# Seven block products instead of eight for the first two slices of the down projection in 27 of 36 groups, with gate and up weights streamed slice by slice

**Profiler page.** One profiled execution on the slowest core, in us unless ns is written; L12 is line 12 of the kernel. 1 busy time (PEld: TensorE's weight loads), 2 busy tenths in 40 slices (PEclk: granted clock), 3 DMA queues, 4 the chain that ended last, 5 costly groups with the idle time before them and its releaser, 6 DMA issues.

```text
span 2178.1 us, 27766 instructions
## 1 busy us (share of the span) xinstructions
PE 2167.4 (100%) x9528; PEld 1790.1 (82%) x9528; DVE 1450.9 (67%) x2373; ACT 1185.4 (54%) x2190; POOL 0.2 (0%) x4
## 2 busy tenths in 40 slices
PE   9999999999999999999999999999999999999999
PEld 7888888888888888888888888888888888888887
DVE  8887657666667666665676567665666566765557
ACT  6656555554555555555555555555555555545454
POOL 0000000000000000000000000000000000000000
PEclk9999999999999999999999999999999999999999
DMA  5444932574355724484356634483257435572200
GB/s 215 170 185 159 372 127 108 193 291 172 147 193 185 295 91 166 151 297 164 139 193 235 239 132 173 160 316 127 100 193 291 172 147 192 194 281 89 97 30 39
DMA packets 65789, 393.21 MB, mean 181 GB/s; under 512 B 7472, under 2 KB 7472, under 8 KB 52784
## 3 DMA queue, kind: packets, MB, share of 16 engines
q1 hardware_dynamic: 65504, 390.92, 48.0%
q10 hardware_dynamic: 144, 0.52, 0.1%
HBM read 263.49 MB, written 130.02 MB: 181 GB/s over the span
## 4 chain that ended last, share of the span: by engine, by line
PE 96%; DMA 1%; DVE 1%; ACT 1%; issue 0%; DVEq 0%; ACTq 0%
PE gu_ps L328 20%; PE gu_ps L330 20%; PE gu_ps L329 20%; PE down_ps L337 12%; PE down_ps L339 12%; PE down_ps L338 12%; DMA w_scratch<-split 1%; ACT xop L437 0%; DMA stage<-w 0%; DVE w_lo L508 0%; ACT gu_ps L467 0%; ACT h L501 0%; DVE h_lo L508 0%; DVE u L584 0%; DVE h L626 0%
## 5 line engine op out<-in xcount | busy, mean ns | idle before, releaser
L328 PE MATMUL gu_ps<-xop,w_hi 128*128 128x512 f32 x2016 | 786.9, 390 | 4.2 <-ACT gu_ps L467 1.6
L329 PE MATMUL gu_ps<-xop,w_lo 128*128 128x512 f32 x2016 | 785.4, 390 | 0.0
L330 PE MATMUL gu_ps<-xop,w_hi 128*128 128x512 f32 x2016 | 785.4, 390 | 0.0
L612 DVE TENSOR_TENSOR u<-p_sb,gu_ps 128x512 f32<-128x512 f32 x288 | 198.1, 688 | 646.2 <-PE gu_ps L330 645.5
L501 ACT ACTIVATE h<-gu_ps 128x512 f32<-128x512 f32 x288 | 172.3, 598 | 539.9 <-PE gu_ps L330 539.9
L328 PEld LDWEIGHTS gu_ps<-xop,w_hi 128*128 128x128 f32 x2016 | 378.6, 188 | 88.3 <-ACT gu_ps L467 4.5
L337 PE MATMUL down_ps<-h_hi,w_hi 128*128 128x512 f32 x1152 | 449.0, 390 | 1.4 <-DVE work L595 0.7
L339 PE MATMUL down_ps<-h_lo,w_hi 128*128 128x512 f32 x1152 | 448.8, 390 | 0.0
L338 PE MATMUL down_ps<-h_hi,w_lo 128*128 128x512 f32 x1152 | 448.8, 390 | 0.0
L330 PEld LDWEIGHTS gu_ps<-xop,w_hi 128*128 128x128 f32 x2016 | 378.6, 188 | 78.4
L329 PEld LDWEIGHTS gu_ps<-xop,w_lo 128*128 128x128 f32 x2016 | 378.7, 188 | 77.5
(11 more groups left out here) (34 smaller groups left out, 528.5 us busy)
## 6 DMA issues: line engine op xcount, KB each, us to landing
xop<-x_scratch SPq DMA_DIRECT2D x32, 3584.0 KB, 14.0
w_scratch<-split SPq DMA_DIRECT2D x128, 576.0 KB, 4.6
w_hi<-w_scratch SPq DMA_DIRECT2D x64, 576.0 KB, 6.9
w_lo<-w_scratch SPq DMA_DIRECT2D x64, 576.0 KB, 8.6
acc_scratch<-out_acc SPq DMA_DIRECT2D x32, 1024.0 KB, 6.6
out_acc<-acc_scratch SPq DMA_DIRECT2D x32, 1024.0 KB
stage<-w SPq DMA_DIRECT2D x72, 384.0 KB, 3.6
x_scratch<-xop SPq DMA_DIRECT2D x4, 3584.0 KB, 13.6
```

The costliest lines, as they stand in the source:

```text
L328: nc.tensor.matmul(out, w_hi[:, s, c], xop[:, x, b, 0], start=first, stop=False, skip_group_check=True)
L329: nc.tensor.matmul(out, w_lo[:, s, c], xop[:, x, b, 0], start=False, stop=False, skip_group_check=True)
L330: return nc.tensor.matmul(out, w_hi[:, s, c], xop[:, x, b, 1], start=False, stop=True, skip_group_check=True)
L612: nc.vector.tensor_tensor(u2[:, n % 2], p7_sb[:], gu_ps[:, BY, :], ALU.add).then_inc(u2_done, 1)
```

**Starting point.**

| | before |
|---|---|
| median of 3 runs | 2179.39 us |
| profiled execution, its own time | 2179.86 us |
| span of its trace | 2178.1 us |
| TensorE matmuls | 9528, busy 2167.4 us |
| VectorE busy | 1450.9 us (67%) |
| ScalarE busy | 1185.4 us (54%) |
| DMA, mean over the span | 181 GB/s |
| granted TensorE clock | 1.000 |

**Reference program.**

```python
g = jnp.einsum('bsd,edf->ebsf', h, Wg)
u = jnp.einsum('bsd,edf->ebsf', h, Wu)
expert_outs = jnp.einsum('ebsf,efd->ebsd', jax.nn.silu(g) * u, Wd)
expert_output = jnp.einsum('be,ebsd->bsd', gating_probs, expert_outs)
shared = jnp.einsum('bsf,fd->bsd', jax.nn.silu(h @ Sg) * (h @ Su), Sd)
return x + (1.0 - sg) * expert_output + sg * shared
```

**Patch.** In groups 8 to 34 the down products of slices 0 and 1 are taken together: four blocks of h, four blocks of down weights, seven block products instead of eight. Their operands are seven blocks of h or of sums of h (hop), split into high and low as before, and four sums of down weights (ds_w), prepared as a ninth task of each expert. The seven products lie in the slices with f = 2 (products 1, 5, 2) and f = 3 (products 6, 7, 3, 4); between them ScalarE copies partial sums out of PSUM (take_p1, take_p156) and VectorE adds them (add_p15, add_total).

The gate and up weights no longer stay in SBUF: four slots of a slice each (gu_w) are loaded from DRAM for each of the 280 slices after the first expert's first eight; the down weights stay in SBUF. The sums of a group are copied out of PSUM by ScalarE (copy_sums) and scaled and added by VectorE in later slices. The preparation of the next expert's weights moves to other slices (PREP_LATER). The core of the diff:

```diff
+DOWN = {1: (HB11, None, (0, D1)), 2: (HB21, None, (1, D1)), 3: (HB22, S4, None), 4: (HT4, None, (1, D2)),
+        5: (HT1, S1, None), 6: (HT2, S2, None), 7: (HT3, S3, None)}
...
+    FIRST, END = 2 * NP, NG - 1
+    def seven(m):
+        return FIRST <= m // NF < END and m % NF < 2
...
-        w_hi = sb("w_hi", [P, NF, NOPER * P], F32R)
-        w_lo = sb("w_lo", [P, NF, NOPER * P], F32R)
+        gu_w = sb("gu_w", [P, 4, 2, NGU * P], F32R)
+        dn_w = sb("dn_w", [P, NF, 2, 2 * P], F32R)
+        ds_w = sb("ds_w", [P, 2, 4 * P], F32R)
         xop = sb("xop", [P, 2, NX, 2, TB], F32R)
+        hop = sb("hop", [P, 7, 2, TB], F32R)
...
+        PREP_LATER = (0, 4, 6, 8, 12, 14, 16, 20, 22)
...
+                return [base + r for r in PREP_FIRST[s]]
+            r = base + PREP_LATER[s + 1]
+            return [r, r, r + 1]
...
+            def load_gu(n):
+                e, s = n // NF // NP, n % NF
+                sp.wait_ge(p_done[3], n - 3)
+                if e == 0:
+                    sp.wait_ge(gu_stored[n % 4], 16 * (NF // 4))
+                else:
+                    sp.wait_ge(split_hi_stored, 16 * (task_of(e, s) - NF + 1))
+                    sp.wait_ge(split_lo_stored, 16 * (task_of(e, s) - NF + 1))
+                sp.dma_start(gu_w[:, n % 4].bitcast(F32),
+                             w_scratch[e % 2 * NF + s, :, :, :NGU * P]).then_inc(gu_landed[n % 4], 16)
...
+            def bank_wait(t, g):
+                if g > COPIED:
+                    pe.wait_ge(closed[t], g - COPIED)
+                elif g > 0:
+                    pe.wait_ge(scaled_done[t], g)
...
+            def down_product(p, g):
+                j = g - FIRST
+                o, a, raw = DOWN[p]
+                pe.wait_ge(olo_done[o], j + 1)
+                if raw is None:
+                    pe.wait_ge(ds_landed, 16 * (g // NP - 1))
+                    hi, lo = (ds_w[:, i, a * P:(a + 1) * P] for i in range(2))
+                else:
+                    s, b = raw
+                    pe.wait_ge(dn_landed[s], 16 * (g // NP))
+                    hi, lo = (dn_w[:, s, i, (b - D1) * P:(b - D1 + 1) * P] for i in range(2))
+                if p in (1, 7):
+                    bank_wait(0, g)
+                elif p == 5:
+                    bank_wait(1, g)
+                elif p in (2, 6):
+                    pe.wait_ge(p15_added, j + 1)
+                elif p == 3:
+                    pe.wait_ge(p156_taken, j + 1)
+                elif p == 4:
+                    pe.wait_ge(p5_taken, j + 1)
+                out = {1: C11, 2: C11, 3: C12, 4: C21, 5: C22, 6: C12, 7: C21}[p]
+                nc.tensor.matmul(out, hi, hop[:, o, 0], start=p in (1, 5, 7), stop=False, skip_group_check=True)
+                nc.tensor.matmul(out, lo, hop[:, o, 0], start=False, stop=False, skip_group_check=True)
+                nc.tensor.matmul(out, hi, hop[:, o, 1], start=False, stop=True,
+                                 skip_group_check=True).then_inc(q_done[p], 1)
...
+            def down_second(m):
+                if seven(m):
+                    down_product((5, 7)[m % NF], m // NF)
+                else:
+                    down(0, 1, m).then_inc(d_done[0], 1)
+            def down_third(m):
+                if seven(m):
+                    if m % NF == 0:
+                        down_product(2, m // NF)
+                    else:
+                        down_product(3, m // NF)
+                        down_product(4, m // NF)
+                else:
+                    down_wait(1, m)
+                    down(1, 0, m)
+                    down(1, 1, m).then_inc(d_done[1], 1)
...
+            def round_operand(o, g):
+                j = g - FIRST
+                if o in hsum_done:
+                    act.wait_ge(hsum_done[o], j + 1)
+                else:
+                    act.wait_ge(h_done[o == HB22], g * NF + (o != HB11) + 1)
+                if o < 4:
+                    act.wait_ge(d_done[o % 2], plain(g * NF - 2 + o // 2) + 1)
+                elif j > 0:
+                    act.wait_ge(q_done[{HT3: 7, HT2: 6, HT4: 4}[o]], j)
+                nc.scalar.copy(hop[:, o, 0], made_of(o)).then_inc(ohi_done[o], 1)
...
+            def take_p1(g):
+                j = g - FIRST
+                act.wait_ge(q_done[1], j + 1)
+                if j > 0:
+                    act.wait_ge(total_done, j)
+                nc.scalar.copy(taken[:], C11).then_inc(p1_taken, 1)
+            def take_p156(g):
+                j = g - FIRST
+                act.wait_ge(q_done[6], j + 1)
+                nc.scalar.copy(taken[:], C12).then_inc(p156_taken, 1)
+            def copy_sums(t, c):
+                act.wait_ge(d_done[t], plain((c + 1) * NF))
+                act.wait_ge(acc_done[t], c)
+                nc.scalar.copy(work[:, t].rearrange("p k n -> p (k n)"),
...
+                    if second:
+                        round_operand(HB11, g)
+                        round_operand(HT1, g)
+                    if f == 2 and g > COPIED:
+                        copy_sums(1, g - 1)
+                    if third:
+                        take_p1(g)
+                    if fourth:
+                        take_p156(g)
+                        round_operand(HB22, g)
...
+                if m >= 0 and not seven(m) and not fourth:
                     round_h(0, m)
                     round_h(1, m)
+                if third:
+                    round_operand(HT2, g)
+                if fourth:
+                    round_operand(HT4, g)
+                    round_h(0, m)
+                if f == 1 and g > COPIED:
+                    copy_sums(0, g - 1)
                 if n < NU:
                     act.wait_ge(p_done[2], n + 1)
-                    if n >= 2:
-                        act.wait_ge(hlo_done[0], n - 1)
+                    h_free(0, n)
...
+                    if second:
+                        round_operand(HB21, g)
+                    if third:
+                        round_operand(HT3, g)
+                    if fourth:
+                        act.wait_ge(p5_taken, g - FIRST + 1)
+                        nc.scalar.copy(C22, total[:]).then_inc(total_copied, 1)
+                        round_h(1, m)
...
+            def sum_h(o, g):
+                j = g - FIRST
+                a, b = {HT1: (h2[:, 0], h1[:, 0]), HT3: (h2[:, 1], h2[:, 0]), HT2: (h2[:, 1], made_of(HT1)),
+                        HT4: (h1[:, 1], made_of(HT2))}[o]
+                n = g * NF + (o != HT1)
+                dve.wait_ge(h_done[0], n + 1)
+                dve.wait_ge(h_done[1], n + 1)
+                if o in (HT2, HT4):
+                    dve.wait_ge(hsum_done[{HT2: HT1, HT4: HT2}[o]], j + 1)
+                if o == HT4:
+                    dve.wait_ge(olo_done[HT1], j + 1)
+                elif j > 0:
+                    dve.wait_ge(olo_done[{HT1: HT4, HT3: HT3, HT2: HT2}[o]], j)
+                minus(made_of(o), a, b, hsum_done[o])
+            def rest_operand(o, g):
+                dve.wait_ge(ohi_done[o], g - FIRST + 1)
+                minus(hop[:, o, 1], made_of(o), hop[:, o, 0].bitcast(F32), olo_done[o])
+            def add_p15(g):
+                j = g - FIRST
+                dve.wait_ge(p1_taken, j + 1)
+                dve.wait_ge(q_done[5], j + 1)
+                nc.vector.tensor_tensor(C12, taken[:], C22, ALU.add).then_inc(p15_added, 1)
+            def add_total(g):
+                j = g - FIRST
+                dve.wait_ge(p156_taken, j + 1)
+                dve.wait_ge(q_done[7], j + 1)
+                if j > 0:
+                    dve.wait_ge(total_copied, j)
+                nc.vector.tensor_tensor(total[:], taken[:], C21, ALU.add).then_inc(total_done, 1)
+                dve.wait_ge(total_done, j + 1)
+                minus(C21, total[:], C22, p5_taken)
...
+            def scale_sums(t, c):
+                a = work[:, t].rearrange("p k (b n) -> p k b n", b=BPB)
+                x = coef_of(c, t)
+                x = bass.AP(x.tensor, x.offset, [x.ap[0], [0, K], x.ap[1], [0, SEQ]])
+                dve.wait_ge(closed[t], c - COPIED + 1)
+                nc.vector.tensor_tensor(a, a, x, ALU.mult).then_inc(sum_scaled[t], 1)
+            def accumulate_sums(t, c):
+                dve.wait_ge(sum_scaled[t], c - COPIED + 1)
+                dve.wait_ge(acc_landed[c % 2], 32 * (c // 2 + 1))
+                acc = out_acc[:, c % 2, t].rearrange("p k n -> p (k n)")
+                nc.vector.tensor_tensor(acc, acc, work[:, t].rearrange("p k n -> p (k n)"),
+                                        ALU.add).then_inc(acc_done[t], 1)
...
                 if ("sum", n) in prepared:
                     weight_sums(prepared["sum", n])
-                if n < NU:
-                    add_u2(n)
-                if n >= 2 and (n - 2) % NF == NF - 1:
+                if second:
+                    sum_h(HT1, g)
+                    rest_operand(HB11, g)
+                    rest_operand(HT1, g)
+                if third:
```

(280 more changed lines are left out.)

171 lines of the change are left out of this document (85 added, 86 removed).

**Outcome.** The edit cost 1.2% of the run time.

The kernel after the change takes 2204.22 us (median of 4 runs, 2203.92 to 2206.1) against 2179.33 us before (4 runs as well); the ratio is 1.0115 with a 95% interval of 1.0103 to 1.0127. It is slower by 24.9 us, although TensorE does 81 matmuls fewer.

What follows compares the result with a forecast made beforehand. The prediction took TensorE to bound the kernel: 2179.4 us, less 18.4 for the removed products, plus 16.2 of waits (18 x 0.6 + 27 x 0.2), gives 2177 us, range 2161 to 2190.

Steps and rivals of the forecast that it cites:

- The saving: On TensorE: one block product fewer in each of 27 groups, 27 x 0.68 = 18.4 us, all on the path setting the end.
- The step that failed: VectorE in f = 3: the rest of HT4 ends near 6.3 us, product 4 wants it at 6.1; 0.2 us in 27 groups.
- The wait before product 2: In f = 2 of 18 groups: weight-task low parts delay add_p15, so TensorE waits 0.6 us each.
- near 6.0: VectorE in f = 2: claimed end of add_p15 behind the weight task's 1.35 us; TensorE asks for it at 5.4 us.
- I expect no wait: Streamed weights: they arrive three slices ahead, so no wait for them; start and tail stay.
- The way to slower that the prediction named: ScalarE-VectorE chain, f = 2 and 3, 27 groups: steps 0.3 us later add 16 us, about 2193; slower overall had chance 0.26.

**Why the prediction was wrong.**

The main cause of the measured outcome: VectorE delivers three things late, because in its list they stand behind work that nobody waits for yet, and TensorE loses 39 us to them, twice what the seven products save. Two of them are late in all 27 groups: the rests (low parts) of the operands HT2 and HT4, which products 6 and 4 wait for. The third, the partial sum of add_p15 that product 2 waits for, is late in 18. With the three moved forward, and nothing else of the change taken back, the kernel took 2165.26 us instead of 2204.22.

The forecast was 2177 us, 27 us less than was measured. Of these, 16.9 us are waits in f = 3, 6.4 us a wait in f = 2, and 2.8 us are lost near 230 us.

- The saving was right. 81 matmuls less at 0.226 us are 18.4 us. With the waits gone, the kernel took 14.1 us less than before the change; a load that landed late near 230 us, with 3.2 us of wait in that run's trace, takes most of the other 4.
- The step that failed: "In f = 3 the rest of HT4 stands behind add_total's two dependent steps and add_u2 ... 0.2 us more in all 27", as the only wait of f = 3. A second one, before product 6, was not in the sum at all. The rest of HT2 stood behind both sums u and a multiply in f = 2 and began at 1367.34 us in one group, 0.53 us after f = 3 had begun; product 6 is the second product of f = 3. Its weight load came 0.81 us after the last one where 0.23 is the usual distance. With the wait of product 4 (0.65 instead of 0.23) it makes f = 3 longer by 0.8 us in all 27 groups, 22.3 us, where the prediction had 5.4. Product 4's part is some 8 us of that (0.42 us late, 0.12 won back, in 27 groups), so most of it is the wait that was not counted. Taking the two rests earlier, and nothing else, won 22.5 us.
- The wait before product 2 comes from the low parts of a weight task in 18 groups, as the prediction said: right in cause and count, too small in size. It had 0.6 us each, 10.8 in all. The slices show 7.77 - 6.83 = 0.94 us, 17.2 us in all with the other nine groups, and taking the low parts a slice later won 18.6 us, of which 1.5 in f = 3. A part of the difference is a slip in its own sum: 4.8 us for the end of the partial sum and 1.35 for the weight task are 6.15, not "near 6.0", and the sum did end 6.16 us after the first matmul of its slice. For the other 0.2 us, it compared the end of that sum with the start of the matmul; but the product's weight load, held by the same wait, starts 0.23 us before its matmul when nothing waits. The Trainium skill ("TensorE: Matmul & The Clock Gate", Architectural detail: the array is 16× 32×32, not 1× 128×128) says that TensorE's queue can pull weight loads ahead of matmuls in flight; the trace agrees while nothing waits, and shows that a weight load did not run ahead of its product's wait.
- "I expect no wait" for the streamed weights was nearly right. With all of the change but the seven products the kernel took 2182.39 us, 3 us over before, lost near 230 us to one load that landed late (1.8 us) and to a longer wait for ScalarE behind it (2.0 instead of 0.7 us). In the groups with the seven products no wait for a load is left, at 282 GB/s instead of 189 between 1240 and 1480 us.
- The way to slower that the prediction named, each step 0.3 us later than counted, 2193 us, was not what happened: add_p15 ended where the prediction's own terms put it, and one operand had not been followed to its product.

**What to carry to other kernels.**

When a change adds work for a helper engine that runs its list in order, follow every operand of every added product: when it is wanted, by the weight load and not the matmul, and what stands ahead of it in the helper's list; one operand left out cost some 14 us here, against a saving of 18.4 (an estimate: the 22.3 us of f = 3 less 27 x 0.30 for product 4). An engine that is 75% busy over the span can be full for longer than a slice: VectorE here ran from 1360.11 to 1369.22 us with no gap over 0.2 us, and a slice takes 7 to 8 us. Where such a wait shows, look first for work ahead of it that is wanted later, since moving three pieces of VectorE's work turned 1.15% slower into 0.64% faster.

**What the runs showed of the hardware.**

After these waits, the first matmul of a product starts within 0.03 us of its weight load rather than 0.23 us behind it (1365.59 and 1365.56 us for a product 2), and the second weight load follows after 0.11 us instead of 0.23: some 0.12 us of each wait comes back at once. So a weight load that comes 1.04 us late (product 2 in the 18 groups) makes its slice 0.94 us longer.

Streaming the gate and up weights without the seven products, with DMA engines busy 77% instead of 51% of a steady stretch (1000 to 1240 us), left the matmul spacing as it was: 1061 in 240 us in both.
